# Perceiver step on one core: statistics, application and idle products of the second attention rearranged

### Which function is being tuned?

```python
def _L1_attn_ref(x, Wq, Wk, Wv, gn_weight, gn_bias, Wout):
    Q = jnp.einsum('bld,hde->bhle', x, Wq)
    K = jnp.einsum('bld,hde->bhle', x, Wk)
    V = jnp.einsum('bld,hde->bhle', x, Wv)
    scores = jnp.einsum('bhle,bhme->bhlm', Q, K) * Dm[None] / math.sqrt(HEAD_DIM)
    out = jnp.einsum('bhlm,bhme->bhle', scores, V)
    c = combined.transpose(0, 2, 1).reshape(Bq, N_HEADS, HEAD_DIM, Lq)
    mean = jnp.mean(c, axis=(2, 3), keepdims=True)
    var = jnp.var(c, axis=(2, 3), keepdims=True)
    c = (c - mean) / jnp.sqrt(var + EPS)
    c = c * gn_weight[None, :, None] + gn_bias[None, :, None]
    return combined @ Wout

x = x + _L0_xattn_ref(...)   # additive attention over 256 context rows per batch
x = x + _L0_attn_ref(...)    # 16 heads, blocks of 64
x = x + _L0_ffn_ref(...)     # 8 experts, top 2, gated
x = x + _L1_xattn_ref(...)   # memory from the context, RMS norms
x = x + _L1_attn_ref(_layernorm(x, axis=-1), ...)
x = x + _L1_ffn_ref(...)     # 8 experts, top 2, GELU
```

### What was edited?

Four things change, all for the second attention.
- The eighth `decay` is issued ahead of the first `group_stats` on VectorE, and the last quarter of the values ahead of the first `group_sums` on TensorE.
- Scale and shift of the even batches of channel tile 0 are applied by VectorE, those of the odd batches by ScalarE, as was so for tile 1 already. `out_proj` waits for both in both tiles.
- TensorE makes 3, 3 and 9 products of zeros between the sums and ahead of the output projection.
- GpSimd zeroes vz earlier, at the beginning of the first expert layer, and the wait for x that stood ahead of it is gone.

```diff
@@ gpsimd
             pool.tensor_tensor(memn[:], memn[:], bc(V("mnw"), 1, NQ), ALU.mult).then_inc(sem("memn_ready"), 1)
+            pool.memset(vz[:], 0.0).then_inc(sem("vz_zero"), 1)
             more_weights(0, range(E - 1), e0_in, E0_N, e1_in, E1_N)
             gather(0)
             more_weights(0, range(E - 1, E), e0_in, E0_N, e1_in, E1_N)
             rsqrt(4, rstd[:], veps[:], NQ)
             rsqrt(5, rinv[:], veps[:], NQ)
             rsqrt(6, rstd[:], veps[:], NQ)
-            pool.wait_ge(sem("x_ready"), 4)
-            pool.memset(vz[:], 0.0).then_inc(sem("vz_zero"), 1)
@@ scalar
             for k in range(KT):
                 act.wait_ge(sem("gsh_ready"), k + 1)
-                for b2 in range(k, 2):
-                    for q in range(NQ):
-                        b = 2 * q + b2
-                        ins = act.activation(oT[:, k, b * S:(b + 1) * S], bank[RB[k][b2]][:, q * S:(q + 1) * S],
-                                             ACT.Identity, bias=gsh[:, k, b:b + 1], scale=gsc[:, k, b:b + 1])
+                for q in range(NQ):
+                    b = 2 * q + 1
+                    ins = act.activation(oT[:, k, b * S:(b + 1) * S], bank[RB[k][1]][:, q * S:(q + 1) * S],
+                                         ACT.Identity, bias=gsh[:, k, b:b + 1], scale=gsc[:, k, b:b + 1])
                 ins.then_inc(sem("oT_odd1"), 1)
@@ tensor, out_proj
                     pe.wait_ge(sem("oT_odd1"), k + 1)
-                    if k == 1:
-                        pe.wait_ge(sem("oT_ready1"), 1)
+                    pe.wait_ge(sem("oT_ready1"), k + 1)
@@ tensor
             values1(1, (0, 1))
+            values1(1, (2, 3))
             group_sums(0)
-            values1(1, (2, 3))
             group_spread(0)
+            warm(3, 4)
             group_sums(1)
+            warm(3, 4)
             group_spread(1)
+            warm(9, 4)
             out_proj(1, 0, R("ro", KT, D))
             out_proj(1, 1, R("ro", KT, D))
@@ vector, group_shift
-                if k == 0:
-                    return
                 dve.wait_ge(sem("gsh_ready"), k + 1)
                 for q in range(NQ):
                     ins = dve.tensor_scalar(oT[:, k, 2 * q * S:(2 * q + 1) * S], bank[RB[k][0]][:, q * S:(q + 1) * S],
@@ vector
             for i in range(4, 8):
                 decay(i)
-                if i == 6:
-                    group_stats(0)
+            group_stats(0)
             group_deviation(0)
```

### Where does the old version spend its time?

How to read it: one execution, slowest core, us unless ns; L and a number is a source line. 1 busy time by engine, 2 the same in 40 slices (tenths; PEclk the granted TensorE clock), 3 DMA queues, 4 the chain that set the end, 5 groups by cost and what they waited for, 6 DMA issues and landing times.

```text
span 609.5 us, 12892 instructions
## 1 busy us (share of the span) xinstructions
PE 505.9 (83%) x4990; PEld 395.9 (65%) x4990; DVE 341.1 (56%) x632; ACT 316.9 (52%) x327; POOL 253.4 (42%) x162
## 2 busy tenths in 40 slices
PE   7678967967987679798888999997396897999994
PEld 6344534534544336656777999997365796999993
DVE  4989679787976983667453344334855530111114
ACT  1999999999999999235231110110111421222240
POOL 2999678787875973303235000006112050000005
PEclk9899989998998999999979999999599777999997
DMA  8500100020007940790213457486400024455113
GB/s 314 226 2 2 42 29 1 2 69 2 1 1 238 370 153 1 291 428 9 70 44 103 169 204 274 160 310 234 148 1 3 1 71 182 181 186 186 45 34 104
DMA packets 25077, 74.57 MB, mean 122 GB/s; under 512 B 1984, under 2 KB 19904, under 8 KB 22208
## 3 DMA queue, kind: packets, MB, share of 16 engines
q0 software_dynamic: 3840, 44.13, 19.0%
q1 hardware_dynamic: 17440, 25.97, 12.3%
q10 hardware_dynamic: 3744, 3.74, 1.8%
HBM read 57.57 MB, written 16.25 MB: 121 GB/s over the span
## 4 chain that ended last, share of the span: by engine, by line
PE 47%; POOL 16%; issue 10%; DVE 10%; ACT 10%; DMA 5%; SPq 0%; POOLq 0%; DVEq 0%; ACTq 0%
PE bank L1066 9%; PE bank L1105 7%; POOL arena_a L397 6%; POOL arena_s L397 5%; PE bank L1086 5%; PE bank L1079 5%; ACT arena_a L529 5%; PE bank L796 5%; ACT arena_s L529 4%; DVE arena_s L1326 3%; PE bank L713 3%; PE bank L720 2%; PE bank L747 2%; POOL expert_rows L423 2%; DMA arena_b<-expert_out,rid 2%
## 5 line engine op out<-in xcount | busy, mean ns | idle before, releaser
L529 ACT ACTIVATE arena_s<-arena_s 128x4096 f32<-128x4096 f32 x32 | 114.2, 3610 | 0.0
L529 ACT ACTIVATE arena_a<-arena_a 128x4096 f32<-128x4096 f32 x31 | 110.4, 3609 | 0.0
L1326 DVE TENSOR_TENSOR arena_s<-bank,arena_c 128x2048 f32<-128x2048 f32 x64 | 91.5, 1482 | 19.8 <-PE bank L796 19.8
L1326 DVE TENSOR_TENSOR arena_a<-bank,arena_c 128x2048 f32<-128x2048 f32 x64 | 91.3, 1482 | 14.2 <-PE bank L796 14.1
L397 POOL TENSOR_TENSOR arena_s<-arena_b,arena_c 128x1536 f32<-128x1536 f32 x32 | 88.1, 2761 | 24.6 <-PE bank L796 24.6
L796 PE MATMUL bank<-arena_a,wz 128*32 128x256 f32 x1024 | 66.8, 408 | 37.0 <-ACT arena_a L529 22.4
L397 POOL TENSOR_TENSOR arena_a<-arena_b,arena_c 128x1536 f32<-128x1536 f32 x32 | 88.0, 2762 | 18.7 <-PE bank L796 17.0
L1513 DVE COPY arena_c<-bank 128x256 f32<-128x256 f32 x26 | 11.0, 424 | 121.1 <-PE bank L1045 120.0
L796 PEld LDWEIGHTS bank<-arena_a,wz 128*32 128x32 f32 x1024 | 34.1, 117 | 68.3 <-ACT arena_a L529 31.8
L796 PE MATMUL bank<-arena_s,wz 128*32 128x256 f32 x1024 | 60.9, 381 | 13.2 <-ACT arena_s L529 13.2
L373 POOL TENSOR_TENSOR token<-mhalf 128x1 f32<-128x1 f32 x14 | 2.6, 186 | 166.1 <-DVE arena_c L1527 120.9
(11 more groups left out here) (255 smaller groups left out, 818.4 us busy)
## 6 DMA issues: line engine op xcount, KB each, us to landing
arena_s<-e_in POOLq DMA_DIRECT2D x4, 2694.0 KB, 10.6
arena_a<-e_in POOLq DMA_DIRECT2D x4, 2694.0 KB, 16.2
arena_s<-e_in POOLq DMA_DIRECT2D x4, 2180.0 KB, 8.5
arena_a<-e_in POOLq DMA_DIRECT2D x4, 2180.0 KB, 9.4
expert_rows<-zeros SPq DMA_DIRECT2D x2, 2560.0 KB, 16.2
expert_out<-zeros SPq DMA_DIRECT2D x2, 2560.0 KB, 20.0
arena_c<-ws_in SPq DMA_DIRECT2D x4, 1024.0 KB, 5.5
expert_out<-arena_c ACTq DMA_DIRECT2D x24, 128.0 KB, 1.7
```

What stands on the lines that cost most here:

```text
L529: act.activation(hj, hj, ACT.Tanh).then_inc(sem("h_tanh"), 1)
L1326: ins = dve.tensor_tensor(h[:, b2, xs], bc(text, 1, nx), bc(features(p, jj, b2, xs, slice(0, KT)), 3, T), ALU.add)
```

### What were the times without the change?

| what | us |
|---|---|
| median of 3 executions | 610.38 (610.28 to 610.72) |
| the profiled execution, its time | 611.34 |
| the profiled execution, its span | 609.5 |
| TensorE busy in the span | 505.9 (83%) |
| VectorE, ScalarE, GpSimd busy | 341.1, 316.9, 253.4 |

### What was predicted before the run?

The change was taken to act on a serial stretch of engine hand-overs, with the output projection waiting for oT. Projection 3.1, reordering 0.1 and zeroing 0.4 sum to 3.6 us saved, giving 606.8 us, range 604.8 to 609.0.

### Did it help?

New time over old: 0.9968, so close to no change.

The kernel after takes 607.67 us (median; 606.20 to 609.70) against 610.38 before. The mean of the thirteen executions of each is 607.94 against 609.89, which is the ratio of 0.9968, with a 95% interval of 0.9953 to 0.9983: 2.0 us saved, between 1.0 and 2.9. The medians alone differ by 2.7. What follows goes by the ratios. The executions of these two kernels spread over about 3.5 us each, so a difference between two single ones says little.

What follows compares the result with a forecast made beforehand.

Steps and rivals of the forecast that it cites:

- The idle products hold the clock: Before the output projection: fifteen products of zeros fill TensorE's idle time; projection ends near 476.0, not 479.1: 3.1 us, earlier start included.
- The reordering gives 0.1 us: Second attention's statistics: last values start about a microsecond earlier, but first sums and deviations come behind them; 0.1 us counted.
- Sharing the application: Tile 0's scale and shift split between ScalarE and VectorE: projection can start at about 472.4, 1.3 us earlier, within the 3.1.
- The earlier zeroing of vz, 0.4 us: VectorE's normalisation without the memset beside it: ln complete 1.4 us earlier, but idle TensorE products until 445.2 leave 0.4 us.
- The tail, "otherwise unchanged": After the second attention: the second expert layer starts 3.6 us earlier, TensorE-bound and otherwise unchanged.
- The way to slower: Added products don't hold the clock, or move low-clock stretches onto routing and first expert tiles: 614 us; chance of slower 0.03.

### Why was the prediction right in its time and wrong in two of its steps?

The forecast was 606.8 us, between 604.8 and 609.0, faster; measured were 607.67 us against 610.38, ratio 0.9968 (0.9953 to 0.9983), 2.0 us saved where 3.6 were forecast. The main cause of the measured gain is the idle products ahead of the output projection. Without them the kernel took 609.71 us, ratio 1.0000 (0.9979 to 1.0021), and the projection's sixteen instructions 6.44 us instead of 3.62. With the old order they were worth 2.9 us: ratio 0.9932 (0.9910 to 0.9955) with them, 0.9980 (0.9962 to 0.9998) without. Single traces show less: from the second statistics to the end of the projection 11.36 us with them and 12.36 without in the new order, 10.17 and 11.42 in the old. So the size is known only roughly. The main loss inside the change is the new order of the instructions on TensorE and VectorE, which by the times gave back up to 2.2 us. That the time fell inside the forecast range is in part luck: the parts other than the order gave 4.1 us where 3.5 were forecast, and this covered some of what the order cost.

- **"The idle products hold the clock": right in effect, wrong in mechanism.** The projection did run at full clock, as forecast, in 3.62 us where 3.46 were counted. But the clock was not held: it was granted at 0.61 from 466 to 470 us and 0.54 from 470 to 474, and 1.00 from 474 to 478. It fell between 466.5 and 467.0, just as the first idle products ran, after a stretch with TensorE busy for 1.48 of 4 us, and came back between 473.5 and 474.0, shortly before the projection. The price the prediction missed is that they run at half clock themselves: the last nine took 3.98 us, and the projection started at 473.87, 1.31 us after its input was ready at 472.56. In the two kernels with the first sums ahead of the last values they took 2.25 us and held up nothing. In one of these, with TensorE's order alone put back, the clock stayed at 1.00 from 462 to 474 us, so there the idle products did hold it. The Trainium skill, page "TensorE: Matmul & The Clock Gate", section "What's actually happening", has only two levels, half and full, set by recent activity. The traces agree: in the half microseconds around the idle products of the kernel after, the granted clock is 0.50 or 1.00 and in between only in the two in which it changed, and nine idle products took 4.19 us almost wholly at the one level and 2.25 at the other.
- **"The reordering gives 0.1 us": the step that failed.** Issuing the last values ahead of the first sums, and the eighth decay ahead of the first statistics, cost up to 2.2 us: with both old orders and all else as after, the kernel took 606.29 us, ratio 0.9932 against 0.9968; with TensorE's order alone put back 606.71 us, ratio 0.9953 (0.9935 to 0.9972). The intervals of the first pair overlap by 0.0002 and those of the second clearly, so the size is open; the trace has the mechanism. The prediction saw that the first sums come behind the last values, but counted only the products of those. In all three kernels with the sums behind them, TensorE stood still for 2.10 us before the last of these products, waiting for nothing that the profile shows. In the five with the sums ahead the last standstill was 0.29 to 0.89 us, but TensorE did not go on with the last products much sooner: 3.96 us after its restart in the middle of the values in three of the five and 3.4 in two, against 3.99. The sums used the time, instead of standing behind it. The first statistics had long been done, but VectorE works in order, and the second statistics stood behind deviations that waited for the sums: they began 8.66 to 9.02 us after the first product of the values, against 6.84 to 7.83.
- **Sharing the application: right.** The projection could start 1.3 us earlier, said the forecast. From the application's start to the projection passed 2.53 us before and 1.34 with the sharing added and no idle products, 1.2 us less. In the kernel after it was still 2.60, since the slowed idle products took that place. By the times the sharing alone is worth about 0.7 us (ratio 0.9980 against 0.9991), inside the intervals.
- **The earlier zeroing of vz, 0.4 us: right.** The four normalisations took 1.38 us instead of 2.83, the forecast 1.4. Moving the zeroing alone gave 609.07 us, ratio 0.9991 (0.9972 to 1.0009), about 0.5 us and not clear of noise. What is left of the 1.45 us depends on the idle products before the transposes: where these lasted 8.3 us or more, 16.7 or 16.8 us passed from the normalisation to the first product of the values instead of 17.1; where they ended sooner, 15.7 to 16.4.
- **The tail, "otherwise unchanged": right where it was seen.** From the residual add to the row numbers of the routing all kernels with a part of the change took 11.93 to 11.94 us, against 12.37 in the one trace before, where the first routing products took 2.36 us instead of 1.92 and ten idle products behind them held up the next product. What followed took 115 to 118 us without relation to the change.
- **The way to slower, 5 us more at half clock in the routing and the first expert tiles, did not come.** The low-clock stretch from 485 to 490 us is there before and after, with 0.50, and from 490 to 500 the clock was 0.96 after against 0.79 before.

How it adds up: 0.5 us for the zeroing, 0.7 for the sharing and 2.9 for the idle products make 4.1; the new order takes back 2.2, and 2.0 are left. Each part is the difference between the ratios of two kernels that follow each other in this list, so that the sum comes out is no check of it. Each ratio has an interval of 0.9 to 1.4 us to either side. Which of the three groups of idle products (3, 3 and 9) the gain needs was not measured.

What stays open is why TensorE stood still. Instruction transfers of 16 KB fit in time: in the kernel after one such packet moved at 461.9 us, and TensorE went on at 464.61, 2.7 us later; before, one at 460.9 and TensorE went on at 463.24. In all eight kernels each of the two standstills ended 2.2 to 2.8 us after such a packet. It fits that TensorE's instructions came too late where hundreds of 15 ns products follow each other. No run changed the code's place alone, so this is argued, not shown.

### What carries over to other kernels?

Ahead of a wait on another engine, put what that engine needs next in front of bulk work, also where the bulk looks short: an engine works in order, and any standstill in the bulk, of whatever cause, goes into the chain. Idle products that bring the clock back for a following block of real products can pay (here 2.0 to 2.9 us by the times, 1.0 to 1.3 in single traces), but they take nearly twice as long while the clock is low (4.19 us against 2.25 for nine). Look at the first real product: if it starts later than its input is there, the idle products hold it up. To size them so that they end before the input is ready even at half clock is advice from these traces; no kernel here had another number of them. Where executions spread over 3 us, take the gain of a part from timed comparisons and only the mechanism from one trace.

### What did the runs show of the hardware that was not expected?

**TensorE stood still among small products, with nothing in the profile that it waited for.** The values are products of 64 x 32 weights by 64 columns, 115 recorded in 1.73 us, 15 ns each. All eight kernels measured here stood still once for 1.14 to 1.57 us in the middle of them, and once more near the end, for 0.29 to 2.10. The DMA of the kernel after in the stretch from 461 to 463.5 us (slices of 1/40, then the queues) has one transfer:

```profile
DMA packets 1, 0.02 MB, mean 7 GB/s; under 512 B 0, under 2 KB 0, under 8 KB 0
## 3 DMA queue, kind: packets, MB, share of 16 engines
q8 instruction: 1, 0.02, 3.5%
```

The Trainium skill, page "Runtime: NRT & Kernel Launch", section "Instruction fetch mechanics", says that instructions come in blocks of 16 KiB, 256 each, and calls the cost of a boundary "mostly hidden". The packets agree with the size, and so do the counts: between the two restarts TensorE has 127 recorded products and as many weight loads in the kernel after, 254 instructions, and 126 and 127, together 253, in the kernel before. The standstills, 3.5 us of a stretch of 7.6 in the kernel after, are not hidden; if they are this fetch, which no run isolated, the measurement goes ahead of the page.

**One memset blocked one VectorE instruction whole.** The view of the normalisations before (durations in ns, min/median/max):

```profile
L1234 DVE TENSOR_SCALAR ln<-x,mv,rstd x4: 394/401/1864, 443.3 to 445.7; 128x256 f32<-128x256 f32 x4
```

and after:

```profile
L1234 DVE TENSOR_SCALAR ln<-x,mv,rstd x4: 405/407/411, 441.5 to 442.5; 128x256 f32<-128x256 f32 x4
```

Three ran at their usual 0.4 us, and the first lasted 1.86 us, until just after GpSimd's memset (443.17 to 444.97) was over: not a slowdown of all four, but one wait. The Trainium skill, page "SBUF — State Buffer", section "Who interferes with whom", says that VectorE in its two-port modes, which tensor_scalar can enter, contends with GpSimd for a shared pair of ports, and that the first to issue holds the pair for its whole instruction. The trace agrees: the memset had started 0.09 us ahead of the instruction that was held.
